# Register loads without a limit check, and a quantised MLP shared out over four engines

**Profiler page.** How to read it: one execution, slowest core, us unless ns; L and a number is a source line. 1 busy time by engine, 2 the same in 40 slices (tenths; PEclk the granted TensorE clock), 3 DMA queues, 4 the chain that set the end, 5 groups by cost and what they waited for, 6 DMA issues and landing times. The chain is left out here.

```text
span 3290.1 us, 78798 instructions
## 1 busy us (share of the span) xinstructions
PE 2774.9 (84%) x25545; PEld 1824.1 (55%) x25546; DVE 1931.1 (59%) x5006; ACT 1595.4 (48%) x4199; POOL 1084.7 (33%) x1909
## 2 busy tenths in 40 slices
PE   6999999999999610899999759999999999999555
PEld 3666666666666410566666426666666666666322
DVE  4666666666666466222222346666666666666597
ACT  4555555555555332333333345555555555555233
POOL 3434343343433200222222234443443343343202
PEclk9999999999999855899999769999999999999775
DMA  2000000000000163000000430000000000000201
GB/s 77 16 22 14 16 18 15 20 14 21 14 15 15 47 206 97 25 28 29 27 29 29 137 108 22 16 14 21 14 14 15 20 14 15 20 14 9 72 0 40
DMA packets 80237, 111.73 MB, mean 34 GB/s; under 512 B 9066, under 2 KB 66362, under 8 KB 79626
## 3 DMA queue, kind: packets, MB, share of 16 engines
q1 hardware_dynamic: 74666, 95.48, 9.3%
q0 software_dynamic: 5472, 14.95, 1.4%
HBM read 86.54 MB, written 23.86 MB: 34 GB/s over the span
## 5 line engine op out<-in xcount | busy, mean ns | idle before, releaser
L330 POOL TENSOR_SCALAR att_probs<-att_probs,att_rinv 100x361 f32<-100x361 f32 x1024 | 592.1, 591 | 1191.1 <-DVE att_rinv L536 1187.9
L542 DVE COPY att_pt<-att_ptps 128x300 f32<-128x300 f32 x1024 | 433.5, 464 | 276.7 <-PE att_ptps L706 273.3
L436 ACT ACTIVATE att_probs<-att_masked,att_negmax 100x361 f32<-100x361 f32 x512 | 301.4, 590 | 378.0 <-DVE att_negmax L528 333.6
L436 ACT ACTIVATE att_probs<-att_score,att_negmax 100x361 f32<-100x361 f32 x512 | 283.5, 559 | 295.1 <-DVE att_negmax L531 293.7
L417 ACT ACTIVATE att_k_hi<-att_ring 128x361 f16<-128x361 f32 x512 | 241.7, 472 | 300.5 <-PE att_ring L658 291.4
L724 PE MATMUL att_av<-att_pt,att_v 128*64 128x100 f32 (+1 forms) x6144 | 378.5, 258 | 3.0 <-DVE att_pt L542 2.8
L528 DVE CUSTOM_DVE_ANT_0 att_masked<-att_score,att_maskb 100x361 f32<-100x361 f32 x512 | 252.1, 530 | 204.7 <-PE att_score L697 198.8
L724 PEld LDWEIGHTS att_av<-att_pt,att_v 128*64 128x64 f32 (+1 forms) x6144 | 278.1, 136 | 142.3 <-issue 136.6
L706 PE MATMUL att_ptps<-att_ident,att_probs 100*128 100x100 f32 x3072 | 352.8, 250 | 3.8 <-POOL att_probs L330 3.3
L706 PEld LDWEIGHTS att_ptps<-att_ident,att_probs 100*128 100x128 f32 x3072 | 309.5, 140 | 75.8 <-POOL att_probs L330 6.9
L531 DVE TENSOR_REDUCE att_negmax<-att_score 100x2 f32<-100x722 f32 x256 | 232.2, 907 | 167.2 <-PE att_score L697 165.8
(11 more groups left out here) (280 smaller groups left out, 6546.5 us busy)
## 6 DMA issues: line engine op xcount, KB each, us to landing
route_w_stage<-in_moe_w SPq DMA_DIRECT2D x64, 316.0 KB, 3.3
att_c_main<-in_ctx_main SPq DMA_DIRECT2D x64, 180.5 KB, 2.6
att_c_rem<-in_ctx_rem SPq DMA_DIRECT2D x64, 180.5 KB, 2.6
rows<-att_out SPq DMA_DIRECT2D x64, 100.0 KB
sum_y<-moe_y SPq DMA_DIRECT2D x10, 640.0 KB, 9.6
att_x<-in_x SPq DMA_DIRECT2D x32, 100.0 KB
route_x<-rows SPq DMA_DIRECT2D x5, 640.0 KB, 5.4
moe_xn<-route_xn SPq DMA_DIRECT2D x5, 640.0 KB, 3.8
```

What stands on the lines that cost most here:

```text
L330: nc.gpsimd.tensor_scalar(probs[:, h % 4, 0:KEYS], probs[:, h % 4, 0:KEYS], rinv[:, h:h + 1], 1.0, ALU.mult, ALU.mult).then_inc(norm_done, 1)
L436: nc.scalar.activation(probs[:, h % 4, 0:KEYS], src, ACT.Exp, scale=sign, bias=negmax[:, h:h + 1], accum_out=rowsum[:, h:h + 1]).then_inc( ...
L542: nc.vector.tensor_copy(pt_sb[:, h % PT_RING, :], pt_ps[h % 2][:, 0:KEY_TILES * SEQ]).then_inc(pt_done, 1)
```

**Old kernel.**

| | before |
|---|---|
| time, median of 3 (lowest to highest) | 3293.26 us (3292.49 to 3294.58) |
| profiled execution: time, span | 3291.94 us, 3290.1 us |
| mean granted TensorE clock | 0.928 |
| busy: PE, VectorE (DVE), ScalarE (ACT), GpSimd (POOL) | 84%, 59%, 48%, 33% of the span |
| L1449 PE, first matmul of an expert's half, x456: idle before | 55.8 us, "issue" |
| L1746 store of an output tile, x25: issue to landing, median | 1.7 us |
| L330 POOL tensor_scalar on 100x361 f32, in attention | 591 ns each |

**Task.**

```python
def _L0_ffn_ref(x, ...):                      # 8 experts, F = 816, top 2
    scores = softmax(xf @ gate_w.T + gate_b)
    top_w, top_idx = lax.top_k(scores, 2)     # normalised, scattered to comb
    # per expert: h = silu((xf @ gw.T + gb) * (xf @ uw.T + ub))
    #             acc = acc + w[:, None] * (h @ dw.T + db)

def _L1_ffn_ref(x, clip_x, clip_down, w_gate, w_up, w_down):   # I = 704
    def _act_fake_quant(x, clip_factor):
        scale = sigmoid(clip_factor) * jnp.max(jnp.abs(x)) / QMAX
        return jnp.clip(_ste_round(x / scale), -QMAX - 1.0, QMAX) * scale
    xq = _act_fake_quant(x, clip_x[0])
    gate = einsum('bsh,ih->bsi', xq, _weight_fake_quant(w_gate))
    up = einsum('bsh,ih->bsi', xq, _weight_fake_quant(w_up))
    h = _act_fake_quant(silu(gate) * up, clip_down[0])
    return einsum('bsi,hi->bsh', h, _weight_fake_quant(w_down))

x = x + _L0_xattn_ref(_layernorm(x), ctx_768, ...)
x = x + _L0_ffn_ref(_layernorm(x), ...)
x = x + _L1_xattn_ref(_layernorm(x), ctx_768, ..., mask)
x = x + _L1_ffn_ref(_layernorm(x), ...)
```

**Patch.** It does two things. The register loads of the experts no longer compare each value with its limit. In the MLP, every second unit's product goes from VectorE to GpSimd: ScalarE copies and scales the up half from PSUM to SBUF, and GpSimd multiplies; VectorE takes the largest magnitude of every unit, one unit later than before. In the second half ScalarE does the scaling and rounding (with four buffers in place of two), VectorE clips, multiplies by the scale row and adds the residual rows, and GpSimd takes off the rounding constant and converts. TensorE waits for the up copy instead of the product where the product is GpSimd's. (The order of the attention's projection jobs, which the change's name also mentions, is the same in both kernels.)

```diff
--- before.py
+++ after.py
@@ -1478,7 +1478,8 @@
                 def entries(table, b, n, limit):
 
                     return nc.values_load_multi_w_load_instructions(table[0:1, bass.ds(b, n)], engines=[pe.engine],
-                                                                    min_val=0, max_val=limit)[1]
+                                                                    min_val=0, max_val=limit,
+                                                                    skip_runtime_bounds_check_because="a count of seven comparisons times a fixed stride")[1]
 
                 def body(b, par, half, e, e_before, picked):
                     hidden(b, par, 0, e, picked)
@@ -1647,6 +1648,8 @@
 Q_LAST = FFQ - (Q_TILES - 1) * P
 ROUND = 1.5 * 2.0 ** 23
 QCOLS = 512
+HQ_RING = 4
+SILU_RING = 4
 Q_CHUNKS = [(at, min(QCOLS, TOKENS - at)) for at in range(0, TOKENS, QCOLS)]
 
 
@@ -1682,8 +1685,8 @@
         diag = sb("diag", [P, 2, P], F32)
         ones = sb("ones", [P, P], F32)
         down_row = sb("down_row", [P, DIM], F32)
-        silu_sb = sb("silu", [P, 2, QCOLS], F32)
-        hq = sb("hq", [P, 2, Q_TILES, P], F32)
+        silu_sb, up_sb = sb("silu", [P, SILU_RING, QCOLS], F32), sb("up", [P, 2, QCOLS], F32)
+        hq = sb("hq", [P, HQ_RING, Q_TILES, P], F32)
         hq16 = sb("hq16", [P, 2, Q_TILES, P], F16)
         out_sb = sb("out", [P, 2, DIM], F32)
         ident = sb("ident", [P, P], F32)
@@ -1713,7 +1716,7 @@
         q_ready, wq_ready = sem("q_ready"), sem("wq_ready")
         w_inv_ready, rounded, clipped, hq_rounded = (sem(s) for s in ("w_inv_ready", "rounded", "clipped", "hq_rounded"))
         t_full, t_done, yt_done, row_full = sem("t_full"), sem("t_done"), sem("yt_done"), sem("row_full")
-        scales_ready = sem("scales_ready")
+        scales_ready, up_done, pool_hid = sem("scales_ready"), sem("up_done"), sem("pool_hid")
         gu_full, silu_done, hid_done = sem("gu_full"), sem("silu_done"), sem("hid_done")
         hq_ready, hq16_ready, o_full, o_mul, o_done = (sem(s) for s in ("hq_ready", "hq16_ready", "o_full", "o_mul", "o_done"))
         stored = [sem(f"stored{i}") for i in range(2)]
@@ -1723,6 +1726,21 @@
         UNITS = [(f, c) for c in range(len(Q_CHUNKS)) for f in range(Q_TILES)]
 
         Q_PARTS = ((0, Q_TILES - 1, P), (Q_TILES - 1, Q_TILES, Q_LAST))
+
+        def on_pool(k):
+
+            return k % 2 == 1
+
+        def pool_units(k):
+
+            return sum(on_pool(i) for i in range(k + 1))
+
+        def wait_product(eng, k):
+
+            if on_pool(k):
+                eng.wait_ge(pool_hid, pool_units(k))
+            else:
+                eng.wait_ge(hid_done, k + 1 - pool_units(k))
 
         def tile_rows(f):
             return P if f < Q_TILES - 1 else Q_LAST
@@ -1767,16 +1785,28 @@
                 nc.gpsimd.tensor_scalar(gate, gate, ROUND + QMAX, ROUND - QMAX - 1.0, ALU.min, ALU.max).then_inc(clipped, 1)
                 pool.wait_ge(clipped, 1)
                 nc.gpsimd.tensor_scalar(w_q[:, 0, :, :].rearrange("p f d -> p (f d)"), gate, -ROUND, 1.0, ALU.add, ALU.mult).then_inc(wq_ready, 1)
-                for k in range(2):
+                def largest_of_all(k):
                     pool.wait_ge(part_ready, k + 1)
                     nc.gpsimd.partition_all_reduce(amax[:, k:k + 1], part[:, k:k + 1], P, bass.bass_isa.ReduceOp.max).then_inc(amax_ready, 1)
 
-                def add_rows(k):
-                    pool.wait_ge(o_mul, k + 1)
-                    nc.gpsimd.tensor_tensor(out_sb[:, k % 2, :], out_sb[:, k % 2, :], x_sb[:, k, :], ALU.add).then_inc(o_done, 1)
+                largest_of_all(0)
+                for k, (f, c) in enumerate(UNITS):
+                    rows, (at, cols) = tile_rows(f), Q_CHUNKS[c]
+                    if on_pool(k):
+                        pool.wait_ge(silu_done, k + 1)
+                        pool.wait_ge(up_done, pool_units(k))
+                        nc.gpsimd.tensor_tensor(h_sb[0:rows, f, at:at + cols], silu_sb[0:rows, k % SILU_RING, 0:cols], up_sb[0:rows, k // 2 % 2, 0:cols],
+                                                ALU.mult).then_inc(pool_hid, 1)
+                largest_of_all(1)
 
                 for k in range(TILES):
-                    add_rows(k)
+                    pool.wait_ge(hq_ready, k + 1)
+                    if k >= 2:
+                        pool.wait_ge(o_full, k - 1)
+                    for lo, hi, rows in Q_PARTS:
+                        last = nc.gpsimd.tensor_scalar(hq16[0:rows, k % 2, lo:hi, :], hq[0:rows, k % HQ_RING, lo:hi, :], -ROUND, 1.0,
+                                                       ALU.add, ALU.mult)
+                    last.then_inc(hq16_ready, 1)
 
             @block.scalar
             def _(act):
@@ -1798,17 +1828,23 @@
                 for k, (f, c) in enumerate(UNITS):
                     rows, cols = tile_rows(f), Q_CHUNKS[c][1]
                     act.wait_ge(gu_full, k + 1)
-                    if k >= 2:
-                        act.wait_ge(hid_done, k - 1)
-                    nc.scalar.activation(silu_sb[0:rows, k % 2, 0:cols], gate_ps[k % 2][0:rows, 0:cols], ACT.Silu,
+                    if k >= SILU_RING:
+                        wait_product(act, k - SILU_RING)
+                    nc.scalar.activation(silu_sb[0:rows, k % SILU_RING, 0:cols], gate_ps[k % 2][0:rows, 0:cols], ACT.Silu,
                                          scale=w_act[0:rows, f:f + 1]).then_inc(silu_done, 1)
+                    if on_pool(k):
+                        if k >= 4:
+                            wait_product(act, k - 4)
+                        nc.scalar.activation(up_sb[0:rows, k // 2 % 2, 0:cols], up_ps[k % 2][0:rows, 0:cols], ACT.Copy,
+                                             scale=w_act[0:rows, Q_TILES + f:Q_TILES + f + 1]).then_inc(up_done, 1)
+                act.wait_ge(scales_ready, 2)
                 for k in range(TILES):
-                    act.wait_ge(hq_ready, k + 1)
-                    if k >= 2:
-                        act.wait_ge(o_full, k - 1)
+                    if k >= HQ_RING:
+                        act.wait_ge(hq16_ready, k - HQ_RING + 1)
                     for lo, hi, rows in Q_PARTS:
-                        last = nc.scalar.activation(hq16[0:rows, k % 2, lo:hi, :], hq[0:rows, k % 2, lo:hi, :], ACT.Copy, bias=-ROUND)
-                    last.then_inc(hq16_ready, 1)
+                        last = nc.scalar.activation(hq[0:rows, k % HQ_RING, lo:hi, :], h_sb[0:rows, lo:hi, P * k:P * (k + 1)], ACT.Copy,
+                                                    scale=inv[0:rows, 1:2], bias=ROUND)
+                    last.then_inc(hq_rounded, 1)
 
             @block.vector
             def _(dve):
@@ -1883,18 +1919,25 @@
                 dve.wait_ge(q_ready, GROUPS)
 
 
+                step(nc.vector.memset(hmaxes[:, :], 0.0))
+
+                def largest(k):
+                    f, c = UNITS[k]
+                    rows, (at, cols) = tile_rows(f), Q_CHUNKS[c]
+                    wait_product(dve, k)
+                    return nc.vector.tensor_reduce(hmaxes[0:rows, k:k + 1], h_sb[0:rows, f, at:at + cols], AX.X, ALU.max,
+                                                   apply_absolute_value=True)
+
                 for k, (f, c) in enumerate(UNITS):
                     rows, (at, cols) = tile_rows(f), Q_CHUNKS[c]
-                    dve.wait_ge(silu_done, k + 1)
-                    nc.vector.scalar_tensor_tensor(h_sb[0:rows, f, at:at + cols], up_ps[k % 2][0:rows, 0:cols],
-                                                   w_act[0:rows, Q_TILES + f:Q_TILES + f + 1], silu_sb[0:rows, k % 2, 0:cols],
-                                                   ALU.mult, ALU.mult).then_inc(hid_done, 1)
-                    if k == 0:
-                        step(nc.vector.memset(hmaxes[:, :], 0.0))
-                    dve.wait_ge(hid_done, k + 1)
-                    last = nc.vector.tensor_reduce(hmaxes[0:rows, k:k + 1], h_sb[0:rows, f, at:at + cols], AX.X, ALU.max,
-                                                   apply_absolute_value=True)
-                step(last)
+                    if not on_pool(k):
+                        dve.wait_ge(silu_done, k + 1)
+                        nc.vector.scalar_tensor_tensor(h_sb[0:rows, f, at:at + cols], up_ps[k % 2][0:rows, 0:cols],
+                                                       w_act[0:rows, Q_TILES + f:Q_TILES + f + 1], silu_sb[0:rows, k % SILU_RING, 0:cols],
+                                                       ALU.mult, ALU.mult).then_inc(hid_done, 1)
+                    if k >= 1:
+                        largest(k - 1)
+                step(largest(len(UNITS) - 1))
                 nc.vector.tensor_reduce(part[:, 1:2], hmaxes[:, :], AX.X, ALU.max).then_inc(part_ready, 1)
                 activation_scale(1)
 
@@ -1912,21 +1955,25 @@
                         dve.wait_ge(stored[k % 2], 16 * (k // 2))
```

(27 more changed lines are left out.)

**Predicted.** TensorE's own queue bounds the experts, two PSUM banks' turn the gate/up loop, VectorE's work the output loop. Savings 34 + 5 + 1 + 15 = 55 us take 3293 to 3238 us, range 3224 to 3257; faster 0.95.

**After the run.** The kernel now needs 1.7% less time.

| | before | after |
|---|---|---|
| time, median | 3293.8 us (4 runs) | 3238.2 us (4 runs, 3235.3 to 3240.7) |
| ratio to before, 95% interval | | 0.9831 [0.9814, 0.9848] |
| profiled execution: span | 3290.1 us | 3237.3 us |
| mean granted TensorE clock | 0.928 | 0.935 |
| experts, first token turn to the last down matmul | 543.0 us | 502.2 us |

The change is faster by 1.7%. The stretches are differences of start times in the two traces: the experts give 40.8 us of the 52.8 us between the spans, the MLP 11.5 us.

What follows compares the result with a forecast made beforehand.

Steps and rivals of the forecast that it cites:

- A comparison costs 0.28 us, 122 of them 34 us: Experts, TensorE's queue at run boundaries: removing 122 comparisons at 0.28 us each saves 34 us, all on the path.
- The load stays: Experts, run boundary: the one 2.2 us load between the assertions remains in TensorE's queue after the change.
- Half-clock matmuls behind the gap: Experts: after each gap about ten matmuls run at half clock, some 1.7 us; a shorter gap may save 5 us.
- The gate/up loop gains about 1 us: Gate/up loop: two PSUM banks' turn sets 2.71 us for two units; freed VectorE time buys about 1 us.
- The output loop comes to 1.75 us a tile and saves 15 us: Output loop: store landing, multiply, clip and add over two buffers give 1.75 us; 25 times 0.6 saves 15 us.
- The step that failed: MLP second half: 15 us saved over 25 tiles; GpSimd's conversion put at 1.3 us, no cost named between the loops.
- The rival: Last stage: GpSimd and VectorE slow each other on SBUF, lengthening it by 15 us: 3305 us; slower given 0.02.
- The rival's other half: Experts: comparisons cost little beside the waiting for the loads; part of the same 3305 us case, slower given 0.02.
- the sum of 55 us: Whole kernel: 34 + 5 + 1 + 15 = 55 us saved, from 3293 to 3238 us.

**Why the prediction was right, and where two of its terms hid another.**

The main cause of the 1.7% is the limit comparison of the experts' register loads. With the comparisons alone put back the kernel took 3282.6 us, against 3238.2 us with the whole change and 3293.8 us before. Among the experts TensorE waited for other engines only once, for 1.7 us, so what its own queue does between runs of eight blocks is on the path: its idle time there was 55.8 us with 122 comparisons, 35.9 us with 57 and 19.6 us with none, 0.3 us a comparison each time. The rest came from the MLP's output loop, from 2.34 to 1.61 us a tile, less 7.4 us that were lost ahead of it.

Point by point:

- *A comparison costs 0.28 us, 122 of them 34 us.* Right. The forecast took the time between the first and the last assertion of a boundary, less the one load in it, and divided by 17. The assertion itself is shown with 18 ns and its register operation with 146 ns; the busy times in the queue would have given 20 us, not 34 us. The spread of the starts gave the price. Measured: 36.2 us of idle time, 0.30 us each.
- *The load stays.* Right: the gap is 1.9 to 2.1 us, and the load that remains in it takes 1.95 us.
- *Half-clock matmuls behind the gap, 5 us more, if the shorter gap avoids part of it.* Right in kind; that the size fits is in part luck. Behind the six 7 us gaps eight to ten matmuls started 0.34 us apart, 51 in all, which at 0.17 us each is an estimated 8.5 us. Behind the gaps of 1.94 to 2.11 us five of six boundaries went on at 0.17 us; at the sixth the clock fell after six matmuls and cost 1.6 us. The experts gained 40.8 us and the idle time 36.2 us, which leaves 4.6 us. That is a net figure also for another reason: in the profiled execution of the changed kernel the last down matmuls of the phase ran 0.21 us apart, against 0.11 us before, which cost it about 2 us.
- *The gate/up loop gains about 1 us, since two PSUM banks turn through matmul, SiLU and product.* The number was right (54.4 to 53.3 us), though nothing was worked out for it; the reason given, the banks' turn, is what the trace shows (2.71 us for two units before, 2.68 us after). With every product left on VectorE the loop took the same 53.3 us, so GpSimd's share of the products is worth nothing in it.
- *The output loop comes to 1.75 us a tile and saves 15 us.* The mechanism was right, the sum was not: the terms named, store 1.7, multiply 0.42, clip 0.62 (15.5 us over 25 tiles) and add 0.42 us, come to 3.16 us over two output buffers, 1.58 us a tile and not 1.75. The chain in the trace is that one and gives 1.61 us a tile, 17.6 us saved.
- *The step that failed: nothing was charged for what GpSimd does between the two loops.* The second half gained 10.5 us, not 15 or 17.6, because its first multiply came 16.2 us after the last reduction over units, before the change 8.8 us. With a product on GpSimd ahead of the maximum across partitions, GpSimd stood idle for 6.0 us ahead of that maximum, behind an entry MODIFY_POOL_CONFIG in its own queue; after it, the first conversion waited again, behind another, and came 3 us after VectorE had clipped its tile (3192.95 against 3189.8). Before the change the same entries stood in the queue, but ahead of the first maximum, where GpSimd waited 12.3 us for VectorE anyway, and behind the second, where it stood idle for 8.7 us. The trace of before held both. Leaving the maximum out took both waits away (second half 47.9 us); leaving the products on VectorE took the first away (3231.8 us for the kernel).
- *The rival: GpSimd and VectorE slow each other by 15 us.* It did not come. VectorE's clip of 128x640 went from 494 to 552 ns, within a loop that still runs at 1.61 us a tile. Whether GpSimd is the reason for the 58 ns was not tried. The trace leaves it open: of the 25 clips the four with GpSimd idle took 476 to 495 ns and all 13 over 500 ns ran beside its work, but eight others beside it took 482 to 485 ns. The rival's other half, that the comparisons cost little beside the loads, fell with the 0.3 us that each of them cost.

The page "GPSIMD Engine Reference" of the Trainium skill, section 2.1 Instruction dispatch, says that the first call of a freshly loaded GpSimd kernel also pays a load of its code of about 6 us, seen in a profile as a gap behind MODIFY_POOL_CONFIG. This trace agrees: 3179.3 to 3185.1, 5.8 us, 5.5 us of it after VectorE's reduction had ended. It shows the like on the way back to ordinary operations: from the entry at 3185.5 to the first conversion at 3192.95 are 7.5 us, and 7.4 us in the kernel with every product on VectorE. Some 4.3 us of them passed anyway until the first tile was scaled and clipped, so about 3 us were lost there.

So the sum of 55 us and the measured 55.6 us agree more closely than their parts, and that is in part luck: the output loop saved 2.6 us more than its 15, and 7.4 us ahead of it were not charged. In the profiled executions the difference is 52.8 us: the experts 40.8 (forecast 39), the gate/up loop 1.1 (1), the second half 10.5 (15).

**What to carry to other kernels.**

When a sequencer stands between two pieces of dense work, price its instructions by how far apart they start, not by their busy times, and add the half-clock matmuls behind the gap; here a check whose assertion is shown with 18 ns cost 0.3 us. Before work is moved to GpSimd, look in its queue for MODIFY_POOL_CONFIG and see whether the move puts ordinary operations between two special ones, or takes away the idle time in which the change of program was hidden. Before an engine is relieved, find out whether the buffers it works through turn any faster without it.

**What the runs showed of the hardware beyond the forecast.**

Shorter gaps can cost more clock than longer ones. With 57 comparisons TensorE stood still for 4.3 to 4.4 us at a boundary and then issued 8 to 14 matmuls or more 0.34 us apart. The experts took 527.1 us, against 500.1 us in a kernel without comparisons (the one with every product on VectorE); less 16.3 us of idle time, 10.7 us went with the half clock. With 122 comparisons it stood still for 7.0 to 7.3 us, 8 to 10 matmuls followed at that pace, and the same account (542.5 - 500.1 us, less 36.2 us of idle time) gives 6.2 us.

The granted clock shows where the difference lies. In the 8 us behind each of the six restarts it was 0.79 to 0.83 with 122 comparisons and 0.63 to 0.84 with 57; taken as time at 0.50, these are an estimated 17 and 26 of the 48 us. At a 7 us gap part of the slow stretch passed while TensorE stood still: before the change the clock was 1.00 from 1388.1 to 1391.6 and 0.50 from 1391.8 to 1398.4, and TensorE restarted only at 1395.04. With 57 comparisons it was 0.50 from 1388.9 to 1395.5, and TensorE restarted at 1389.85, so nearly the whole slow stretch fell on matmuls.

Behind gaps of 2 us the matmuls kept the pace of 2.4 GHz at five of six boundaries. At one the clock fell some 1 us after the restart, in the changed kernel (1659.97) and, at another boundary, in the kernel with every product on VectorE (1523.0) and in that without the maximum across partitions (1526.1). A short gap is thus no assurance of full clock; why just one boundary in six fell is not settled.
